# Attention units of a fused transformer block: where the probabilities are turned, how three normalised chunks are scaled, and where values and quantisation stand against the projection

### Which function is being tuned?

```python
ln_out = _ln(hidden_states, ln_w, ln_b)
q = _ln(_fp8_linear_pertensor(ln_out, wq, wq_scale, q_in_scale).reshape(b, s, g, hpg, d), qln_w, qln_b)
k = _ln(_fp8_linear_pertensor(ln_out, wk, wk_scale, k_in_scale).reshape(b, s, g, d), kln_w, kln_b)
v = _fp8_linear_pertensor(ln_out, wv, wv_scale, v_in_scale).reshape(b, s, g, d)
core = _gqa(q, k, v).reshape(b, s, nh * d)
qx = _ln(_fp8_linear_pertensor(ln_out, wqx, wqx_scale, qx_in_scale).reshape(b, s, g, hpg, d), qxln_w, qxln_b)
kx, vx = jnp.split(jnp.einsum('bsi,oi->bso', cond, w_kv_x), 2, axis=-1)
kx = _ln(kx.reshape(b, sc, g, d), kxln_w, kxln_b)
xout = _gqa(qx, kx, vx.reshape(b, sc, g, d)).reshape(b, s, nh * d)
catq = _div_clamp_fp8(jnp.concatenate([core, xout], axis=-1), proj_smooth)
return jnp.einsum('bsi,oi->bso', catq, wproj) * (proj_in_scale * proj_w_scale)
```

### What was edited?

On TensorE the probabilities of a unit are turned after the scores of the next unit and ahead of its chunks, and no longer at their own unit's end; the values and their matmuls come before the output projection. On ScalarE the copy of the turned probabilities moves between the first and second sum of squares of the next unit. On VectorE the third chunk is scaled right behind the second, before the sum of the exponentials, and the values are quantised before the projected tile is added and summed. A new semaphore, raised after the first 8 of the 32 projection matmuls, frees the first quarter of cat. Behind the units, the last turn but one and its copy are put at their new places, and the first down-weight conversion goes behind them.

```diff
--- before.py
+++ after.py
@@ -1746,6 +1746,7 @@
         wp_ready, mv_done, rs_done, yt_done = (sig("wp_ready", 1), sig("mv2_done", 1), sig("rs2_done", 1),
                                                         sig("yt_done", 1))
         x_done = sem("x2_done")
+        cat_used = sig("cat_used", 1)
 
         wu = cut.region[:, 0:NC3 * ew.size].bitcast(F16).rearrange("p (c l k n) -> p c l k n", c=NC3, l=2, k=KT)
         at = NC3 * ew.size
@@ -1926,11 +1927,11 @@
                                               kT[:, q, g, s], start=True, stop=True)
                     i.then_inc(sc_ready.sem, 1)
 
-                def turn_p(n, te):
+                def turn_p(n):
                     p_done.wait(pe, n, 1)
                     pt_used.wait(pe, n.before(), 1)
-                    if te is not None:
-                        yt_done.wait(pe, te, 1)
+                    if n.off % UN == 1:
+                        yt_done.wait(pe, Tile(n.off // UN - 1, n.reg, 1), 1)
                     for g in range(4):
                         i = pe.transpose(ptb[:, g * P:(g + 1) * P], sc[:, n.parity, g * P:(g + 1) * P], ident[:])
                     i.then_inc(pt_ready.sem, 1)
@@ -1953,6 +1954,8 @@
                         pe.wait_ge(cut.high_done, len(cut.order))
                     for h in range(NH2):
                         i = pe.matmul(ptb[:, 0:D], cat[:, h, :], wp[:, h, :], start=h == 0, stop=h == NH2 - 1)
+                        if h == NH2 // UN - 1:
+                            i.then_inc(cat_used.sem, 1)
                     i.then_inc(wp_ready.sem, 1)
 
                 def ahead(n):
@@ -1965,20 +1968,20 @@
                 def unit(l, n, m, te):
                     if n is not None:
                         scores(n)
+                    if l is not None:
+                        turn_p(l)
                     if m is not None:
                         chunk(m, 1)
                         chunk(m, 2)
                         chunk(m, 3)
+                    if l is not None:
+                        values(l)
                     if te is not None:
                         project(te, l)
-                    if l is not None:
-                        values(l)
                     if m is not None:
                         turn(m, 0)
                         turn(m, 1)
                         turn(m, 2)
-                    if n is not None:
-                        turn_p(n, te)
                     if m is not None and (m.reg is not None or m.off + 1 < UN * NT):
                         chunk(m.after(), 0)
 
@@ -2046,6 +2049,7 @@
                 scores(LAST)
                 for t in range(NT - 1):
                     x_turn(t)
+                turn_p(LAST.before())
                 values(LAST.before())
                 pe.wait_ge(s_xl, 4)
                 pe.wait_ge(s_wr, 2)
@@ -2058,7 +2062,7 @@
                         if t is not None:
                             up(t, c)
                         if first and (t.off, c) == (0, 0):
-                            turn_p(LAST, None)
+                            turn_p(LAST)
                         if first and (t.off, c) == (0, 3):
                             values(LAST)
                         if first and (t.off, c) == (2, 0):
@@ -2129,6 +2133,9 @@
                 def unit(l, n, m, te):
                     if m is not None:
                         mean_square(m, 0)
+                    if l is not None:
+                        copy_p(l)
+                    if m is not None:
                         mean_square(m, 1)
                         mean_square(m, 2)
                     if n is not None:
@@ -2140,8 +2147,6 @@
                         affine(m, 1)
                         affine(m, 2)
                         copy_v(m)
-                    if n is not None:
-                        copy_p(n)
 
                 def copy_p(n):
                     pt_ready.wait(act, n, 1)
@@ -2177,9 +2182,10 @@
                     act.activation(pr[:, t], pr[:, t], ACT.Exp).then_inc(s_e, 1)
                     act.activation(ze[:, t], lg[:, t, E], ACT.Exp, scale=-1.0).then_inc(s_ze, 1)
 
-                down_high(0)
                 x_high(0)
                 x_high(1)
+                copy_p(LAST.before())
+                down_high(0)
                 sub_done.wait(act, LAST, 1)
                 act.activation(sc[:, LAST.parity], sc[:, LAST.parity], ACT.Exp, scale=QSCALE).then_inc(exp_done.sem, 1)
                 x_high(2)
@@ -2370,7 +2376,7 @@
                     pv_ready.wait(v, l, 1)
                     u = l.off % UN
                     if u == 0:
-                        wp_ready.wait(v, Tile(l.off // UN - 1, l.reg, 1), 1)
+                        cat_used.wait(v, Tile(l.off // UN - 1, l.reg, 1), 1)
                     for b in range(2):
                         i = v.tensor_tensor(cat[:, 8 * u:8 * u + 8, b * T:(b + 1) * T],
                                             pv[b][:].rearrange("p (h s) -> p h s", s=T),
@@ -2385,15 +2391,13 @@
                     if m is not None:
                         scale(m, 0)
                         scale(m, 1)
+                        scale(m, 2)
                     if n is not None:
                         inv_sum(n)
-                    if m is not None:
-                        scale(m, 2)
-                    if te is not None:
-                        tile_sums(te)
                     if l is not None:
                         quant_values(l)
                     if te is not None:
+                        tile_sums(te)
                         tile_out(te)
 
                 def tile_row(te):
```

### What does the profiler show before the change?

The page is one execution under the profiler, slowest core; times in us unless marked ns, Lnnn a source line. Parts: engine busy times, 40 slices in busy tenths (PEclk is TensorE's granted clock), DMA queues, the critical chain, the costliest instruction groups (busy, mean ns, idle before and its releaser), DMA issues.

```text
span 859.9 us, 19160 instructions
## 1 busy us (share of the span) xinstructions
PE 731.1 (85%) x6974; PEld 486.8 (57%) x6974; DVE 656.9 (76%) x1251; ACT 508.7 (59%) x1521; POOL 411.8 (48%) x452
## 2 busy tenths in 40 slices
PE   3699788788786996477889999999999879999996
PEld 1255355455564664244556665656565647777775
DVE  4979799587879948679998889898989884544343
ACT  4499666544459465577767768686877632422221
POOL 1844363354453365566746666676667681000000
PEclk9999899988898759699999999999999989999999
DMA  6021101510292500212500000000003000000000
GB/s 207 5 72 20 35 10 20 96 20 14 61 290 67 157 26 1 98 51 89 213 1 2 2 0 1 0 0 0 1 1 106 1 1 2 7 7 13 6 7 13
DMA packets 59271, 36.98 MB, mean 43 GB/s; under 512 B 41184, under 2 KB 50240, under 8 KB 59200
## 3 DMA queue, kind: packets, MB, share of 16 engines
q1 hardware_dynamic: 59200, 36.03, 15.2%
HBM read 30.99 MB, written 5.03 MB: 42 GB/s over the span
## 4 chain that ended last, share of the span: by engine, by line
PE 32%; DVE 12%; ACT 5%; POOL 4%; issue 4%; DVEq 0%; POOLq 0%; ACTq 0%
POOL rq L2244 3%; DVE qn L2344 3%; PE ptb L1955 3%; PE ptb L2042 3%; PE scb L2042 2%; PE scb L1925 2%; PE pjB L1900 2%; PE pv L1945 2%; PE pjC L1914 2%; PE vb L1900 2%; PE pjC L1900 2%; PE pjA L2017 2%; PE pjC L2017 2%; PE pjA L1900 2%; ACT sq L2100 2%
## 5 line engine op out<-in xcount | busy, mean ns | idle before, releaser
L2244 POOL TENSOR_TENSOR rq<-rq,mhalf 128x4 f32<-128x4 f32 x96 | 107.0, 1114 | 7.5
L1210 POOL TENSOR_TENSOR acc<-acc,far 128x488 f32<-128x488 f32 x54 | 58.0, 1076 | 101.2 <-DVE acc L1361 101.1
L1361 DVE SCALAR_TENSOR_TENSOR acc<-ring,cw,acc 128x504 f32<-128x504 f32 x108 | 79.1, 734 | 21.3 <-ACT far L999 19.9
L719 PE MATMUL ring<-region 128*128 128x512 f16 (+1 forms) x156 | 54.1, 362 | 25.4 <-DVE acc L1361 13.9
L998 ACT ACTIVATE acc<-ring,cw 128x512 f32<-128x512 f32 x54 | 36.9, 684 | 57.3 <-PE ring L721 56.5
L2305 POOL TENSOR_TENSOR gs_xq<-gs_xq,spare 128x1 f32<-128x1 f32 x8 | 1.5, 192 | 123.3 <-DVE gs_xq L2498 123.3
L2243 POOL TENSOR_TENSOR rq<-ms,epsw 128x4 f32<-128x4 f32 x96 | 22.7, 236 | 75.3 <-ACT sq L2100 74.6
L720 PE MATMUL ring<-region 128*128 128x512 f16 (+1 forms) x156 | 54.0, 360 | 0.0
L721 PE MATMUL ring<-region 128*128 128x512 f16 (+1 forms) x156 | 53.9, 360 | 0.0
L2114 ACT ACTIVATE qT<-pjA,prm 128x512 f32<-128x512 f32 x32 | 24.9, 778 | 42.3 <-PE pjA L1914 42.3
L2479 DVE SCALAR_TENSOR_TENSOR region<-pjC,gs_xq 128x176 f32<-128x176 f32 (+1 forms) x40 | 16.0, 433 | 38.9 <-ACT gs_xq L2196 38.5
(11 more groups left out here) (348 smaller groups left out, 2298.4 us busy)
## 6 DMA issues: line engine op xcount, KB each, us to landing
region<-in_w SPq DMA_DIRECT2D x8, 512.0 KB, 4.8
region<-in_wproj SPq DMA_DIRECT2D x8, 512.0 KB, 5.8
region<-in_wu SPq DMA_DIRECT2D x4, 704.0 KB, 6.6
gs_xq<-in_w SPq DMA_DIRECT2D x4, 640.0 KB, 5.7
kq<-in_w SPq DMA_DIRECT2D x4, 512.0 KB, 7.8
region<-in_wd SPq DMA_DIRECT2D x4, 512.0 KB, 5.6
ud_dram<-region SPq DMA_DIRECT2D x48, 32.0 KB, 1.7
Ue<-ud_dram SPq DMA_DIRECT2D x3, 512.0 KB, 3.3
```

What stands on the lines that cost most here:

```text
L719: pe.matmul(out, stat_h, mov_h, start=start, stop=False)
L1210: pool.tensor_tensor(a[:, :, 3:], a[:, :, 3:], f[:, :, 0:T - 3], ALU.add).then_inc(summed, 1)
L1361: i = v.scalar_tensor_tensor(dst, src, cw[:, c, 3 - tap:4 - tap], dst, ALU.mult, ALU.add)
L2244: pool.tensor_tensor(rq[:, c], rq[:, c], mhalf[:], ALU.pow).then_inc(rq_done.sem, 1)
```

### How fast was the old version?

| | us |
|---|---|
| median of 3 executions | 863.07 (858.68 to 863.58) |
| profiled execution, its own time | 861.65 |
| its span | 859.9 |

### What was expected?

No engine bounded ordinary units by far, though VectorE had little time free; TensorE ran gapless up to the projection units' turns. From 863 us: 6 us gained, 3 lost, perhaps 1 gained, giving 859 us; 8 in 10 between 850 and 866.

### Faster or slower?

Slower: a run takes 1.0% more time than it did.

| | before | after |
|---|---|---|
| median, us | 863.33 (858.68 to 866.08) | 871.0 (866.36 to 878.98) |
| profiled execution, us | 861.65 | 866.36 |
| its span, us | 859.9 | 864.6 |
| VectorE busy, us | 656.9 | 675.9 |
| first to last scores, us | 316.34 | 322.65 |

The changed kernel is slower by about 1%: the ratio of the executions is 1.0102, with a 95% interval of 1.0052 to 1.0152 (the two medians alone give 1.009). The two profiled spans are only 4.7 us apart, because in the traces the first scores start 3.15 us earlier after the change (361.50 against 364.65 us), in a part of the program that the change doesn't touch (361.42 to 366.80 us over the seven traces of this case).

A forecast was written before the change was run, and what follows sets the result against it.

The forecast's parts named there:

- The step that failed: Ordinary units: VectorE's work stays the same, so some 24 units gain 0.2 to 0.3 us each, 6 us.
- The third chunk's turn lost its wait for VectorE: Ordinary units: the third chunk, scaled without waiting for the exponentials, shortens its turn's 0.83 us wait.
- That VectorE had little time free: Two ordinary units: VectorE is busy 16.97 of 18.10 us, and gaps between instructions leave little of its time free.
- The size of the gain: Ordinary units: an estimated 0.2 to 0.3 us less for each of some 24.
- the turn, now ahead of the turns that bound the next scores: Projection units: turned probabilities ahead of those turns, with no wait to hide in, cost 0.4 us in each of 7.
- the turn in front delays the second chunk: Ordinary units: the turn leaves the unit's end (0.47 us) but delays second chunk and later sums of squares about equally.
- The rival that was named: Projection units: VectorE waits about 1 us for GpSimd's power, ordinary units stay 8.94 us; 873 us; over 1% slower: 0.09.
- the fast side: VectorE, freed of its projection wait, runs ahead; ordinary units about 8.4 us, total 849 us; over 1% faster: 0.2.
- The 1 us hoped for: Behind the last unit: earlier conversion of the turned tokens gives perhaps 1 us.

### Why was the prediction wrong?

The forecast was 859 us, a little faster; the kernel took 871.0 us, and the ratio to before is 1.0102. The main cause of the measured outcome: the change moved GpSimd's weight step (the scaling or subtraction for the expert weights, 1.36 or 1.53 us) fully beside VectorE's clip of cat (the attention values ahead of the output projection; the clip is the first step of their fp8 quantisation), and the clip waits until that step is done. The clip's mean rose from 0.85 to 1.62 us in a stretch where VectorE had little time free. In the 22 units from the second one with a projection to the last scores the changed kernel loses 7.30 us; with that one step moved to a place where GpSimd idled, and all else as changed, the clip took 0.43 us and 5.16 of the 7.30 us came back. There is a second cause, the turn (transposition) of the probabilities, now at the head of the next unit: with it and its copy moved alone, and the clip no longer than before, the 22 units took 4.77 us more. The two do not add up, and no run put the turn back with the rest of the change in place, so how the 7.30 us divide between them is not settled.

- **The step that failed: VectorE does the same work as before, so each ordinary unit gains 0.2 to 0.3 us, 6 us in all.** VectorE had the same instructions, but one of them became 0.77 us longer. The way there: the scaling of the third chunk (0.69 us) went ahead of the sum of the exponentials; so the reciprocal of the sum, the probabilities on GpSimd and the weight step behind them came later (GpSimd's wait for the reciprocal grew from 0.39 to 1.67 us a unit), while VectorE had only the two multiplications of cat (1.24 us) left between the reciprocal and the clip. In the trace before, the step ran from 602.05 to 603.57 us and the clip from 602.85 to 603.85; after, they ran from 563.85 to 565.38 and from 563.96 to 565.66. Beside the step of 1.36 us the clip now takes 1.50 to 1.53 us, beside the one of 1.53 us 1.70. Ordinary units became 0.1 to 0.5 us longer. The third chunk's turn lost its wait for VectorE (0.83 us), as forecast, but the first chunk's turn, which did not wait before, now waits 0.74 us for it. That VectorE had little time free was read rightly, but the prediction didn't ask which of its instructions depends on what GpSimd does at that moment; the clip's own spread before the change, 0.43 to 1.27 us for one shape (shortest, median and longest of 32 in the second view), was the sign:

```profile
602.05 1.52 POOL L2280 TENSOR_TENSOR region<-region  x1
602.85 1.00 DVE L400 TENSOR_SCALAR cat<-cat 128x1024 bf16<-128x1024 bf16 x1
```

```profile
L400 DVE TENSOR_SCALAR cat<-cat x32: 426/815/1274, 386.6 to 707.4; 128x1024 bf16<-128x1024 bf16 x32
```

  The idle time before the clip is nearly nothing and no releaser is named: the wait stands inside the busy time. The Trainium skill ("SBUF — State Buffer", section "Who interferes with whom") says that VectorE and GpSimd share a port pair, that tensor_scalar can enter a mode that takes it, and that the one that issues second fully blocks. The trace agrees: in both cases above the clip ends about 0.28 us behind the end of GpSimd's step.

- **The size of the gain, once the clip is out of the way, was right for two of the three ordinary units.** With GpSimd's weight step moved ahead of the probabilities they are 8.79 and 8.88 us against 8.94 and 9.13 before, 0.15 and 0.25 us less. The unit behind the projection did not gain: 9.08 us against 8.85, as long as with the turn moved alone. So the ordinary units of the stretch, for which 0.2 to 0.3 us each were forecast, gain 0.5 us in all even then: 2.1 us in ten of them, less 1.6 us in the six behind a projection.

- **That the turn, now ahead of the turns that bound the next scores, costs 0.4 us in each of the 7 projection units was right.** The unit went from 12.09 to 12.53 us, and it stayed at 12.52 to 12.58 us in every variant that ran, all of which kept the turn in front; with the turn and its copy moved alone it is 12.57 us. TensorE works there without a gap up to the turns.

- **That the turn in front delays the second chunk by as much as the end of the unit gains was seen, and priced at nothing in the ordinary units; it is not nothing.** With the turn and its copy moved alone, and the clip as it was, the 22 units took 4.77 us more: 0.4 to 0.5 us in the projection unit, 0.23 in the next, 0.08 to 0.09 in the two others, and nothing in those two in the last two full tiles. VectorE's wait for the second chunk rose from 0.35 to 0.68 us a unit; how much of that is the turn on TensorE and how much the copy on ScalarE is open, as no run moved one without the other. With GpSimd's weight step ahead as well, the clip was shorter (0.55 us) and the units were the same. So there are two limits in a row. Scaling the third chunk earlier lifts the one that the turn makes (the order about the projection leaves these two units as they are: 9.11 and 9.22 us with either order), and then the clip's wait, which that same move lengthens, is the next one; only with both out of the way are the two units shorter than before the change.

- **The rival that was named, VectorE waiting about 1 us for GpSimd's power in each projection unit, did occur (0.93 us in the trace) but is not the cause.** With the order about the projection put back alone, 1.3 of the 7.3 us came back, in the unit behind the projection (9.07 us for 9.32). That its 873 us lie near the measured 871.0 is chance. On the fast side, VectorE's wait for the projection, 1.5 us in each projection unit before, did go, but the ordinary units did not fall to about 8.4 us: the shortest in any variant is 8.71 us. The 849 us given for that side are about 1 us less than 24 units at 0.54 us make of 863.

- **The 1 us hoped for from the earlier conversion of the turned tokens behind the last unit did not come.** From the last scores to the end the changed kernel took 1.5 us more. Its trace has the clip beside the last scores at 1.70 us (1.08 before) and a later step of the quantisation at 2.23 us, beside long GpSimd instructions, and GpSimd waits 3.41 us there for the first down-weight conversion on ScalarE, which goes later now (1.73 before). In the other variants, all with the new places behind the units, the same part took 1.4 to 3.3 us more; no run took this part by itself, so its cause stays open.

Of the 7.30 us, 2.6 lie in the six projection units, 3.1 in the units behind them and 1.6 in the ten others. What is left of the loss with GpSimd's step moved ahead, 2.1 us in the 22 units, is made of six projection units at 0.44 us (2.6 us) and 1.6 us in the units behind them, less 2.1 us that the other ordinary units gain.

### What carries over to other kernels?

The busy time of a VectorE instruction need not be a constant of its shape: the clip, always 128x1024 bf16, took 0.43 us alone and up to 1.71 us in the changed kernel. Where one line shows several lengths for one shape, look at what GpSimd runs at that moment, since here the wait was shown as work and had no releaser. Before moving work on one engine, follow what it delays on the next (here sum, reciprocal, probabilities, weight step) and ask what that step will then run beside. A turn or copy moved to the head of a unit delays what stands behind it there: here it cost 0.44 us in the unit that TensorE fills without a gap, and 0.23 us in the one behind it.

### What did the runs show of the hardware that was not expected?

A 128x1024 bf16 clip that takes 0.43 us alone took up to 1.71 us beside a GpSimd tensor_tensor of 704 columns, and ended about 0.28 us behind it, whether it had started 0.1 or 0.8 us after it. So what the overlap costs depends on the two starts, not on a share of the work. Behind the units another step of the quantisation, also 0.43 us alone, took 2.23 us and ended 0.28 us behind a GpSimd instruction of 2.29 us:

```profile
704.46 2.29 POOL L2296 TENSOR_TENSOR region<-region 128x1024 f16<-128x1024 f32 x1
704.80 2.23 DVE L401 TENSOR_SCALAR cmag<-cat 128x1024 uint16<-128x1024 uint16 x1
```

It seems to go the other way too, though no run isolates it: in the changed kernel GpSimd's addition on four columns (L2249), 0.20 us elsewhere, took 0.32 to 0.58 us where VectorE ran the quantisation or the softmax (its mean from 480 to 660 us is 0.30 us, 0.21 before), and in the kernel before GpSimd's power, 1.01 us elsewhere, took up to 1.46 us beside the quantisation. Scaling a chunk out of PSUM was not lengthened by GpSimd: 0.69 us beside its weight step.
